# Row-by-row weights for a graph layer, an earlier turn of x, and a re-cut chain between the graph layers and the experts

### Which function is being tuned?

```python
x = x + gnn(layernorm(x), edges, W1, a_src1, a_dst1, b1, W2, a_src2, a_dst2, b2)   # x: 128 x 768, float32
x = x + ffn(layernorm(x), ...)

def gat_conv(x, src, dst, W, a_src, a_dst, b, heads, out_ch):   # layer 1: 8 heads of 768; layer 2: 1 head
    h = (x @ W).reshape(n, heads, out_ch)
    alpha_src = einsum('nhc,hc->nh', h, a_src)
    alpha_dst = einsum('nhc,hc->nh', h, a_dst)
    e = leaky_relu(alpha_src[src] + alpha_dst[dst], 0.2)
    alpha = softmax of e over the edges with the same dst
    return segment_sum(h[src] * alpha[:, :, None], dst).reshape(n, heads * out_ch) + b

gnn:  gat_conv(elu(gat_conv(x, ..., 8 heads)), ..., 1 head)        # W1: 768 x 6144, W2: 6144 x 768
ffn:  probs = softmax(x @ Wg + bg);  comb = top-1 of 8 experts, weighted by its probability
      y_e = gelu(x @ W1[e] + b1[e]) @ W2[e] + b2[e]                # W1[e]: 768 x 3072, W2[e]: 3072 x 768
      ffn_out = sum over e of y_e * comb
      scores = sigmoid(x @ Wm + bm)   # top 12 of each 32 keep the feature term of a tridiagonal recursion
```

### What does the change do?

The second graph layer's weights are loaded with one row per partition in each group of 128, and aggregate and turn_biases read 128 neighbouring columns. The first half is loaded in three loads, each waited for by itself. x is transposed as it lands; its row mean is spread by a matmul and subtracted from the transposed x. The last head_down finishes its first block of 384 columns first; the products with the attention vectors are taken from PSUM, block by block. The gate's columns have their means subtracted (sums by matmul, in the second layer's attention), so the second turn of x uses x1 as it is; the squares for the variance go to ScalarE. The counts of the warming matmuls change.

```diff
@@ -49,7 +49,7 @@
 ROUND_HALVES = 2 * 2 * QU
 EARLY = 3
 ATONCE = 6
-WARM = (6, 4, 9, 13, 2, 9, 4, 6, 4, 4, 8, 20)
+WARM = (3, 5, 3, 4, 2, 2, 2, 6, 4, 4, 8, 20)
 SLOT_OF = (12, 9, 10, 11, 13, 5, 6, 7, 14, 8, 0, 1, 2, 3, 4, 15)
 UNITS = [("up", 0), ("up", 1), ("down", 0), ("up", 2), ("down", 1), ("up", 3), ("down", 2), ("down", 3)]
...
@@ -267,15 +274,20 @@
                 unit, half = n // 2, n % 2
                 if unit < HEADS:
                     rows_ = gw1[half * 3 * P:(half + 1) * 3 * P, unit * D:(unit + 1) * D]
-                    return rows_.rearrange("(k p) c -> p k c", p=P)
-                at = (unit - HEADS) * D + half * 3 * P
-                return gw2[at:at + 3 * P, :].rearrange("(p k) c -> p k c", p=P)
+                else:
+                    at = (unit - HEADS) * D + half * 3 * P
+                    rows_ = gw2[at:at + 3 * P, :]
+                return rows_.rearrange("(k p) c -> p k c", p=P)
             sp.dma_start(x_sb[:, :], x).then_inc(x_in, 16)
             for n in range(GNN_HALVES):
                 if n >= RING:
                     sp.wait_ge(used, n - RING + 1)
-                sp.dma_start(slots[n % RING][:, :, :], gnn_half(n)).then_inc(gnn_in[n % RING], 16)
+                if n == 0:
+                    for k in range(3):
+                        sp.dma_start(slots[0][:, k, :], gnn_half(0)[:, k, :]).then_inc(first_in[k], 16)
+                else:
+                    sp.dma_start(slots[n % RING][:, :, :], gnn_half(n)).then_inc(gnn_in[n % RING], 16)
                 if n == 0:
                     for j, vectors in enumerate((gas1, gad1)):
...
@@ -445,11 +457,14 @@
             act.wait_ge(used, GNN_HALVES)
+            act.wait_ge(dots2_done, 2)
             S.copy(blocks(h2_sb[:, :]), ps[:, 0:2, 0:HB]).then_inc(h2_ready, 1)
             act.wait_ge(att_shift, 3)
             S.activation(att_p[:, 0, :], att_e[:, 0, :], ACT.Exp, bias=col(MX)).then_inc(att_exp, 1)
-            act.wait_ge(xT_done, 4)
-            S.copy(xT[:, 3:KT, :].rearrange("p k t -> p (k t)"), ps[:, 6, 0:HB]).then_inc(xT_second, 1)
+            act.wait_ge(xT_done, 3)
+            S.copy(xT[:, 0:3, :].rearrange("p k t -> p (k t)"), ps[:, 5, 0:HB]).then_inc(xT_first, 1)
+            act.wait_ge(mean2_ready, 1)
+            S.activation(xc[:, :], x1[:, :], ACT.Square, bias=col(MEAN), accum_out=col(SS)).then_inc(squares, 1)
             act.wait_ge(gate_in, 1)
             S.activation(prob[:, :], prob[:, :], ACT.Exp)
             S.activation(col(SCORE), logit[:, EXPERTS:EXPERTS + 1], ACT.Exp, scale=-1.0).then_inc(gate_exp, 1)
...
@@ -521,27 +536,34 @@
             V.tensor_scalar(ident[:, :], free_f[:, :], part_f[:, :], None, ALU.is_equal).then_inc(consts, 1)
             dve.wait_ge(consts, 1)
+            def take_mean(i):
+                V.tensor_scalar(col(MEAN), col(SUM), 1.0 / D, None, ALU.mult).then_inc(mean_ready, 1)
+                dve.wait_ge(mean_ready, i)
+
             def normalise(source, i):
-                step(V.tensor_scalar(col(MEAN), col(SUM), 1.0 / D, None, ALU.mult))
                 V.tensor_scalar(xc[:, :], source[:, :], col(MEAN), None, ALU.subtract).then_inc(xc_ready, 1)
                 dve.wait_ge(xc_ready, i)
                 step(V.tensor_tensor_reduce(out=xn[:, :], in0=xc[:, :], in1=xc[:, :], scale=1.0, scalar=0.0,
                                             op0=ALU.mult, op1=ALU.add, accum_out=col(SS)))
                 V.tensor_scalar(col(VAR), col(SS), 1.0 / D, EPS, ALU.mult, ALU.add).then_inc(var_ready, 1)
-            def take_xT(i):
-
-                dve.wait_ge(xT_done, 2 * i - 1)
-                V.tensor_copy(xT[:, 0:3, :].rearrange("p k t -> p (k t)"), ps[:, 5, 0:HB]).then_inc(xT_first, 1)
-                if i == 1:
-                    dve.wait_ge(xT_done, 2)
-                    V.tensor_copy(xT[:, 3:KT, :].rearrange("p k t -> p (k t)"), ps[:, 6, 0:HB]).then_inc(xT_first, 1)
+            def take_xT():
+
+                dve.wait_ge(mean_spread, 1)
+                step(V.tensor_copy(mean_row[:, :], ps[:, 4, 0:P]))
+                for half in range(2):
+                    dve.wait_ge(xT_done, half + 1)
+                    V.tensor_tensor(xT[:, 3 * half:3 * half + 3, :],
+                                    ps[:, 5 + half, 0:HB].rearrange("p (k t) -> p k t", k=3),
+                                    mean_row[:, :].unsqueeze(1).to_broadcast([P, 3, P]),
+                                    ALU.subtract).then_inc(xT_first, 1)
             dve.wait_ge(x_in, 16)
             step(V.reduce_sum(col(SUM), x_sb[:, :], AX))
+            take_mean(1)
+            take_xT()
             normalise(x_sb, 1)
-            take_xT(1)
             dve.wait_ge(edges_in, 32)
...
@@ -555,6 +577,13 @@
                                            edges_f[:, j, 8 * c:8 * c + 8].unsqueeze(2).to_broadcast([P, 8, P]),
                                            ALU.is_equal)
                 last.then_inc(hot_ready, 1)
+
+            def centre_gate():
+                dve.wait_ge(gate_sums, 1)
+                step(V.tensor_scalar(gate_mean[:, :], ps[:, 6, 0:EXPERTS + 1], 1.0 / D, None, ALU.mult))
+                V.tensor_tensor(gate_w[:, :, :], gate_w[:, :, :],
+                                gate_mean[:, :].unsqueeze(1).to_broadcast([P, KT, EXPERTS + 1]),
+                                ALU.subtract).then_inc(gate_centred, 1)
             def take_counts():
                 dve.wait_ge(hot_used, 4)
...
@@ -663,21 +692,25 @@
             elu_out(15)
-            dve.wait_ge(h2_ready, 1)
+            def dot2(j, b):
+                return V.tensor_tensor_reduce(out=xn[:, b * HB:(b + 1) * HB], in0=ps[:, b, 0:HB],
+                                              in1=att2_rows[:, j, b * HB:(b + 1) * HB], scale=1.0, scalar=0.0,
+                                              op0=ALU.mult, op1=ALU.add, accum_out=alpha2[:, j, b:b + 1])
+
             dve.wait_ge(spread, HEADS + 1)
-            for j in range(2):
-                dot = V.tensor_tensor_reduce(out=xc[:, :], in0=h2_sb[:, :],
-                                             in1=att2_rows[:, j, :], scale=1.0, scalar=0.0,
-                                             op0=ALU.mult, op1=ALU.add, accum_out=alpha2[:, j, :])
-                if j == 0:
-                    dot.then_inc(alpha_used, 1)
-                    dve.wait_ge(alpha_used, HEADS + 1)
-            dot.then_inc(alpha_used, 1)
-            dve.wait_ge(alpha_used, HEADS + 2)
+            dve.wait_ge(h2_half, 1)
+            step(dot2(0, 0))
+            dot2(1, 0).then_inc(dots2_half, 1)
+            dve.wait_ge(dots2_half, 1)
+            dve.wait_ge(used, GNN_HALVES)
+            dot2(0, 1).then_inc(alpha_used, 1)
+            dve.wait_ge(alpha_used, HEADS + 1)
+            dot2(1, 1).then_inc(dots2_done, 2)
+            dve.wait_ge(dots2_done, 2)
             e, p = att_e[:, 0, :], att_p[:, 0, :]
             dve.wait_ge(att_scores, 3)
-            step(V.tensor_scalar(p, ps[:, 4, 0:P], alpha2[:, 1, :], None, ALU.add))
+            step(V.tensor_scalar(p, ps[:, 4, 0:P], alpha2[:, 1, 0:1], alpha2[:, 1, 1:2], ALU.add, ALU.add))
             step(V.scalar_tensor_tensor(out=e, in0=p, scalar=0.2, in1=p, op0=ALU.mult, op1=ALU.max))
             step(V.tensor_tensor(e, e, mask_bias[:, :], ALU.add))
             step(V.reduce_max(col(MX), e, AX))
...
@@ -689,14 +722,23 @@
             V.reciprocal(col(RS), col(SS))
             dve.wait_ge(att_turned, 3)
             V.tensor_copy(att_T[:, 0, :], ps[:, 4, P:2 * P]).then_inc(att_ready, 1)
-            dve.wait_ge(out2_done, 1)
+            centre_gate()
             dve.wait_ge(att_ready, 3)
-            step(V.scalar_tensor_tensor(out=blocks(x1[:, :]), in0=ps[:, 2:4, 0:HB], scalar=col(RS),
-                                        in1=blocks(x1[:, :]), op0=ALU.mult, op1=ALU.add, accum_out=col(SUM)))
-            normalise(x1, 2)
-            take_xT(2)
+            for b in range(2):
+                dve.wait_ge(out2_done, b + 1)
+                V.scalar_tensor_tensor(out=x1[:, b * HB:(b + 1) * HB], in0=ps[:, 2 + b, 0:HB], scalar=col(RS),
+                                       in1=x1[:, b * HB:(b + 1) * HB], op0=ALU.mult, op1=ALU.add,
+                                       accum_out=sums2[:, b:b + 1]).then_inc(x1_half, 1)
+            dve.wait_ge(x1_half, 2)
+            step(V.tensor_scalar(col(SUM), sums2[:, 0:1], sums2[:, 1:2], None, ALU.add))
+            V.tensor_scalar(col(MEAN), col(SUM), -1.0 / D, None, ALU.mult).then_inc(mean2_ready, 1)
+            dve.wait_ge(xT_done, 4)
+            V.tensor_copy(xT[:, 3:KT, :].rearrange("p k t -> p (k t)"), ps[:, 6, 0:HB]).then_inc(xT_second, 1)
+            dve.wait_ge(mean2_ready, 1)
+            dve.wait_ge(squares, 1)
+            V.tensor_scalar(col(VAR), col(SS), 1.0 / D, EPS, ALU.mult, ALU.add).then_inc(var_ready, 1)
             dve.wait_ge(rstd_ready, 2)
-            V.tensor_scalar(xn[:, :], xc[:, :], col(RSTD), None, ALU.mult).then_inc(xn_ready, 1)
```

(89 more changed lines are left out.)

### Where does the old version spend its time?

One profiled execution on the slowest core, in us unless ns is written; L12 is line 12 of the kernel. 1 busy time (PEld: TensorE's weight loads), 2 busy tenths in 40 slices (PEclk: granted clock), 3 DMA queues, 4 the chain that ended last, 5 costly groups with the idle time before them and its releaser, 6 DMA issues.

```text
span 526.2 us, 6648 instructions
## 1 busy us (share of the span) xinstructions
PE 484.2 (92%) x2566; PEld 258.4 (49%) x2566; DVE 134.2 (25%) x354; ACT 62.4 (12%) x119; POOL 35.4 (7%) x53
## 2 busy tenths in 40 slices
PE   7999999999999999999999999888879888887982
PEld 6666676677569445444444443333334333332451
DVE  7464685446016301000100110100100010010156
ACT  0211121011001112111111110110110011010000
POOL 3431250000000401000000000000000000000000
PEclk9999999999999999999999999999999999999996
DMA  8999977864999799999999999999999999999900
GB/s 279 374 380 402 419 283 264 278 257 140 415 411 419 259 404 413 419 407 413 413 409 411 411 420 407 415 413 408 410 411 421 408 414 413 408 411 411 380 2 30
DMA packets 47132, 190.24 MB, mean 362 GB/s; under 512 B 5678, under 2 KB 5886, under 8 KB 36876
## 3 DMA queue, kind: packets, MB, share of 16 engines
q1 hardware_dynamic: 43820, 189.56, 91.0%
q10 hardware_dynamic: 2720, 0.41, 0.5%
q0 software_dynamic: 576, 0.06, 0.1%
HBM read 189.62 MB, written 0.39 MB: 361 GB/s over the span
## 4 chain that ended last, share of the span: by engine, by line
PE 67%; DMA 19%; SPq 9%; DVE 3%; issue 1%; POOL 0%; POOLq 0%; DVEq 0%
PE ps L1115 29%; DMA slot<-in_L_ffn_W 19%; PE ps L939 12%; PE ps L979 12%; SPq L308 9%; PE ps L919 3%; PE ps L967 3%; PE ps L1088 2%; PE ps L1125 2%; PE ps L1184 0%; PE ps L911 0%; PE ps L949 0%; DVE cf_w L821 0%; PE ps L998 0%; PE ps L1064 0%
## 5 line engine op out<-in xcount | busy, mean ns | idle before, releaser
L1115 PE MATMUL ps<-slot,gathered 128*64 128x384 f32 x768 | 135.0, 492 | 18.6 <-DMA slot<-in_L_ffn_W 18.6
L1115 PE MATMUL ps<-slot,hidden 128*64 128x384 f32 x768 | 135.8, 492 | 8.5 <-DMA slot<-in_L_ffn_W 8.0
L1115 PEld LDWEIGHTS ps<-slot,gathered 128*64 128x64 f32 x768 | 51.4, 136 | 94.1 <-issue 56.1
L1115 PEld LDWEIGHTS ps<-slot,hidden 128*64 128x64 f32 x768 | 52.6, 136 | 72.9 <-issue 57.1
L773 DVE TENSOR_TENSOR biased<-ps,b_T 128x384 f32<-128x384 f32 x32 | 17.8, 557 | 232.4 <-PE ps L1125 232.4
L939 PE MATMUL ps<-slot,xT 128*128 128x384 f32 x192 | 64.3, 488 | 0.0
L979 PE MATMUL ps<-slot,eluT 128*128 128x384 f32 x192 | 63.1, 486 | 0.0
L979 PEld LDWEIGHTS ps<-slot,eluT 128*128 128x128 f32 x192 | 36.0, 190 | 23.8
L939 PEld LDWEIGHTS ps<-slot,xT 128*128 128x128 f32 x192 | 35.6, 190 | 23.0 <-DMA slot<-in_L_gnn_W 0.7
L463 ACT COPY upper<-ps 128x384 f32<-128x384 f32 x32 | 15.3, 478 | 136.3 <-PE ps L1115 136.3
L467 ACT ACTIVATE hidden<-biased 128x384 f32<-128x384 f32 x32 | 16.7, 523 | 91.4 <-DVE biased L773 91.4
(11 more groups left out here) (259 smaller groups left out, 213.1 us busy)
## 6 DMA issues: line engine op xcount, KB each, us to landing
slot<-in_L_ffn_W SPq DMA_DIRECT2D x128, 1152.0 KB, 19.9
slot<-in_L_gnn_W SPq DMA_DIRECT2D x32, 1152.0 KB, 13.1
x_sb<-in_x SPq DMA_DIRECT2D x1, 384.0 KB, 3.2
out<-xc SPq DMA_DIRECT2D x1, 384.0 KB, 2.4
wv_half<-in_L_ffn_Wv ACTq DMA_DIRECT2D x2, 96.0 KB
b_rows<-in_L_ffn_b ACTq DMA_DIRECT2D x1, 96.0 KB
rows<-in_L_gnn_a_src POOLq DMA_DIRECT2D x3, 3.0 KB, 5.0
rows<-in_L_gnn_a_dst POOLq DMA_DIRECT2D x3, 3.0 KB, 5.3
```

The source lines that it names most:

```text
L1115: last = T.matmul(ps[b * CAP:(b + 1) * CAP, bank, 0:HB], stationary(half, k), half_unit(i)[:, k, b * HB:(b + 1) * HB], start=(first_k and ...
```

### What were the times without the change?

| | before |
|---|---|
| time, median of 3 | 529.17 us |
| profiled execution, its time | 528.02 us |
| profiled execution, its span | 526.2 us |
| TensorE matmul busy | 484.2 us (92%) |
| loads, mean over the span | 362 GB/s |
| SyncE's load queue, longest wait for L967 (aggregate) | 13.0 us |
| SyncE's load queue, longest wait for L1115 (experts) | 19.2 us |
| granted TensorE clock, mean | 0.991 |

### What happened to the run time?

New time over old: 0.9888, so faster.

The changed kernel takes 522.59 us (median of 5 runs) against 529.02 us in the same series: a ratio of 0.9888 (95% interval 0.9876 to 0.9901), 6.4 us by the medians or 1.1% by the ratio.

The account below looks back on a forecast made before the run. The prediction took the expert loads to set the pace, their unbroken run starting once TensorE frees slots. Aggregate 5.5, routing chain 3.1 and start 0.2 sum to 8.8 us off 529.2, or 520.4 us, 8 in 10 between 517.5 and 523.5.

Parts of the forecast that it names:

- The path: Up to the first experts: whatever shortens TensorE's stretch there arrives at the end whole, until the load gap is used up.
- the chain: Routing, from the end of the second graph layer to the logits: 3.1 us saved, logits at 164.7 us.
- the gap: Expert loads in slice 13, at the first experts: room for 4.9 us of gain from the routing chain alone.
- the start: Before the second half's matmuls, which wait for their load until 12.88 us: 0.2 us saved.
- The step that was mis-sized: Aggregate in the graph layers: 96 instructions, each 0.058 us shorter without the strided stationary operand, 5.5 us saved.
- The way to the other side: Routing chain to first expert round: fewer warming matmuls halve TensorE's clock, taking back 10 us, about 531; slower: 0.04.

### Why was the prediction right, and which term was mis-sized?

The prediction was 520.4 us, in a range of 517.5 to 523.5, with 92% for faster. The measured 522.59 us lies in the range; the gain is 6.4 us by the medians (5.5 between the two profiled executions) where 8.8 were forecast.

**The path held.** The prediction said that the load stream sets the pace to the end, that it starts its unbroken run only when TensorE begins to use expert weights, and that whatever shortens TensorE's stretch up to there arrives whole. So it came out, and this is the main cause of the gain: the first expert matmul came 5.1 us earlier (168.16 against 173.29 us), 2.4 us from the graph layers and 2.75 us from the chain behind them, and the rest of the span stayed at 352.5 us (352.9 before). By the prediction's own estimate the gap that takes up such a gain, 4.9 us in the loads at the first experts, fell to 13.02 x (1 - 337/415) = 2.4 us. Of the 3.3 us that the profiles show less than the 8.8 forecast, 2.6 are missing in aggregate, 0.8 at the start and 0.4 in the chain; 0.5 came in elsewhere.

**The step that was mis-sized: "TensorE is never idle there, so 96 instructions should give back 96 x 0.058 = 5.5 us."** (The product is 5.57; the unrounded difference gives 5.5.) It brought 2.9 us. The price of an instruction was right: aggregate's took 0.169 us with every third column as stationary operand and 0.112 us with neighbouring columns. But the first eight of the sixteen aggregates gained only 0.13 us, and the last eight all of their 2.77 us. Among the first eight VectorE also takes the heads' dots (their products with the attention vectors), and its elu, which aggregate waits for two steps later, was stretched by GpSimd: a min and a max that take 0.36 us alone took 1.35 and 1.94 us while GpSimd spread vectors over the partitions. Beside the last eight neither dots nor broadcasts ran. TensorE's slow aggregate had hidden the wait: in the trace of the kernel before, the same max beside the same broadcast takes 1.94 us as well, and TensorE does not wait. Two different edits to the changed kernel showed it: holding two broadcasts until later brought the kernel from 522.17 to 520.07 us, and doing elu in three VectorE instructions that free PSUM after the first brought it to 520.04 us; the four pairs of aggregate with the head_up among them went from 19.60 to 17.31 and 16.97 us. Holding the same broadcasts in the kernel before gave a ratio of 0.9995 (0.9984 to 1.0005). A step that never waits is bound by itself only until it is made faster; the prediction priced it without asking what its partner on VectorE had in reserve; in this stretch that reserve let through 0.13 of the 2.8 us.

The Trainium skill's page "SBUF — State Buffer", in the section "Who interferes with whom", says that GpSimd and certain VectorE instructions, tensor_scalar in a two-port mode among them, exclude each other for a whole instruction. The trace agrees: the stretched ones, 1.35 and 1.94 us against 0.36 us, are tensor_scalar from SBUF to SBUF and end within 0.3 us of a broadcast, while the bias addition, which reads PSUM, kept its 0.56 us. That they ran in such a mode no run here shows by itself.

**The chain was sized about right.** Forecast were 3.1 us to the logits, measured 2.74. The softmax came 1.4 us sooner (1.6 forecast); that the logits would then wait behind squares, variance, power and xn (the normalised x1) was seen, and priced a little low: they started 9.9 us after the second layer where the forecast's figures give 9.5. With xn moved behind the routing decision, the stretch from the second layer to the first expert matmul fell from 15.39 to 14.79 us. With only the chain changed the kernel took 525.24 us against 528.50.

**The start had the wrong sign, by little.** Forecast were 0.2 us gained; the second half's matmuls started 0.64 us later. That its load, not the first half's, would decide was right: TensorE began the first half 1.3 us earlier and then stood still for 1.86 us. The split of the first half's load seems to delay the second half's, by an amount that varies: in six profiles with the split and all small loads at the start the second half's matmuls began at 12.96 to 13.60 us, in five without it by about 12.9. None of it shows in the time: with the start alone changed the ratio was 0.9998.

**The way to the other side did not come.** It was that TensorE, with fewer warming matmuls, would idle in the chain and its clock fall to half. TensorE's longest wait in the chain was 0.6 us, its granted clock was 1.00 from 150 to 170 us, and the mean over the span was 0.991, as before.

### What carries over to other kernels?

When a step on the critical engine gets faster, price the gain against the slack of the engine that feeds it or frees its buffers, stretch by stretch: here half of sixteen equal steps gained all and half gained almost nothing. Look there for instructions whose duration in the trace is several times that of their twins, and for what another engine does at the same time; here the trace of the kernel before already had them. A gain ahead of a stream of loads arrives whole only as long as the stream still has a gap; measure the gap before and after.

### What did the runs show of the hardware?

- A stationary operand with a stride of three float32 costs an instruction of aggregate 0.057 us more than a contiguous one (0.169 and 0.112 us per instruction, moving 128 columns; the mean weight load takes 0.260 and 0.191 us). The Trainium skill's page "SBUF — State Buffer", in the section "Door 1: The DMA port swizzle", says "So how far you can stride for free depends on dtype: 4 fp32, 8 bf16, 16 int8." Read as a stride of up to four float32 that is free, this does not agree with the trace for TensorE's weight load at a stride of three; the same paragraph asks for at least two accesses to each line of 16 bytes, and a stride of three float32 gives 1.33 on average.
- GpSimd's broadcasts hold up VectorE's SBUF-to-SBUF tensor_scalar until about 0.2 us after they end: 1.35, 1.94 and 1.25 us instead of 0.36. With elu in three instructions a sum of two SBUF operands was caught in the same way, 1.89 us instead of 0.56.
- After TensorE had stood still for 8.8 us in the run with the small loads issued late, its granted clock was 0.50 (the 1.2 GHz level) from 42 to 48 us and 0.90 on average from 48 to 52 us.
- The eight small loads of that run, issued between 16.8 and 27.9 us beside the weight stream, had landed in full only at 42.4 us.
